# Low halves of the second weights stored in DRAM in the first tile and loaded with the weights later

**Trace summary.** One profiled execution on the slowest core, in us unless ns is written; L12 is line 12 of the kernel. 1 busy time (PEld: TensorE's weight loads), 2 busy tenths in 40 slices (PEclk: granted clock), 3 DMA queues, 4 the chain that ended last, 5 costly groups with the idle time before them and its releaser, 6 DMA issues.

```text
span 2485.4 us, 30339 instructions
## 1 busy us (share of the span) xinstructions
PE 2315.7 (93%) x10216; PEld 1862.1 (75%) x10216; DVE 1737.4 (70%) x3819; ACT 1076.9 (43%) x1597; POOL 1225.1 (49%) x1105
## 2 busy tenths in 40 slices
PE   6588969998999999999999999999999999999999
PEld 5366758877787778877777777877788777877877
DVE  5479736887469775796659875696767966597434
ACT  2234424444354454455435453544544444353333
POOL 2027861377417771377414763177622775147720
PEclk9789989999999999999999999999999999999999
DMA  2543424553357543675347853598626973268843
GB/s 106 201 138 75 75 50 170 157 107 69 73 181 145 90 74 114 174 123 118 73 149 179 115 77 68 176 162 101 81 91 185 127 97 71 75 130 119 101 115 106
DMA packets 160504, 288.13 MB, mean 116 GB/s; under 512 B 49246, under 2 KB 49246, under 8 KB 156766
## 3 DMA queue, kind: packets, MB, share of 16 engines
q1 hardware_dynamic: 127582, 285.61, 52.8%
q0 software_dynamic: 32768, 0.59, 1.0%
HBM read 240.76 MB, written 45.00 MB: 115 GB/s over the span
## 4 chain that ended last, share of the span: by engine, by line
PE 47%; DVE 18%; POOL 18%; issue 10%; ACT 3%; SPq 2%; DMA 1%; ACTq 0%; DVEq 0%; POOLq 0%
POOL routing L1234 18%; PE bank L361 15%; PE bank L363 15%; PE bank L362 15%; PE bank L358 2%; SPq L392 2%; DVE first0L L966 1%; DVE first1L L966 1%; DVE den L818 1%; DVE gate L985 1%; DVE mx L807 1%; DVE seen L927 1%; DVE share L923 1%; DVE second1L L972 1%; DVE same L913 1%
## 5 line engine op out<-in xcount | busy, mean ns | idle before, releaser
L1234 POOL DMA_INDIRECT routing<-share,place x1024 | 1124.6, 1098 | 751.0 <-DVE place L932 390.4
L361 PE MATMUL bank<-zT,first0H 128*128 128x512 f32 x768 | 309.5, 403 | 27.4 <-DVE first0L L966 14.7
L361 PE MATMUL bank<-zT,first1H 128*128 128x512 f32 x768 | 309.5, 403 | 19.3 <-DVE gate L980 12.7
L363 PE MATMUL bank<-zT,first0L 128*128 128x512 f32 x768 | 304.8, 397 | 0.0
L362 PE MATMUL bank<-zT,first0H 128*128 128x512 f32 x768 | 304.8, 397 | 0.0
L363 PE MATMUL bank<-zT,first1L 128*128 128x512 f32 x768 | 304.8, 397 | 0.0
L362 PE MATMUL bank<-zT,first1H 128*128 128x512 f32 x768 | 304.6, 397 | 0.0
L1161 ACT ACTIVATE hid0H<-gate 128x512 fp32r<-128x512 f32 x128 | 80.9, 632 | 433.3 <-PE bank L363 222.7
L1226 POOL TENSOR_TENSOR xt<-xt,bd_row 128x512 f32<-128x512 f32 x32 | 50.2, 1574 | 401.2 <-DVE zn L752 389.1
L1161 ACT ACTIVATE hid1H<-gate 128x512 fp32r<-128x512 f32 x128 | 80.9, 632 | 352.7 <-PE bank L363 185.7
L361 PE MATMUL bank<-second0H,hid0H 128*128 128x512 f32 x512 | 203.1, 397 | 0.0
(11 more groups left out here) (158 smaller groups left out, 4854.4 us busy)
## 6 DMA issues: line engine op xcount, KB each, us to landing
stage<-in_mlp SPq DMA_DIRECT2D x128, 512.0 KB, 7.7
stage<-in_experts SPq DMA_DIRECT2D x256, 256.0 KB, 2.7
routing<-zero SPq DMA_DIRECT2D x64, 512.0 KB, 4.4
stage<-in_mlp SPq DMA_DIRECT2D x128, 256.0 KB
dense<-routing SPq DMA_DIRECT2D x128, 256.0 KB, 3.6
routing<-share,place POOLq DMA_INDIRECT x1024
xt<-in_x SPq DMA_DIRECT2D x32, 256.0 KB, 6.0
plane<-in_wqT SPq DMA_DIRECT2D x8, 1024.0 KB, 7.5
```

The lines of the kernel that those rows point to most:

```text
L361: pe.matmul(o, lH, rH, start=start, stop=False)
L363: return pe.matmul(o, lL, rH, start=False, stop=stop)
L1234: g_.indirect_dma_start(out=table[i], out_offset=bass.IndirectOffsetOnAxis(ap=place[i % 2][:, t, k:k + 1], axis=0), in_=share[i % 2][:, t, ...
```

**Old kernel.**

| what | value |
|---|---|
| time, median of 3 runs | 2487.07 us (2485.87 to 2491.21) |
| the profiled execution: its time, its span | 2486.59 us, 2485.4 us |
| TensorE matmul busy | 2315.7 us (93%) |
| VectorE busy | 1737.4 us (70%) |
| ScalarE busy | 1076.9 us (43%) |
| GpSimd busy | 1225.1 us (49%) |
| moved by DMA | 288.13 MB, 116 GB/s on average |
| packets under 2 KB | 49246 of 160504 |
| granted TensorE clock, mean | 0.977 |

**Reference program.**

```python
x = x + attention(layernorm(x), ctx, ctx)          # 16 heads, 77 context rows
h = layernorm(x)                                   # 2 x 2048 tokens, 512 wide
# product-key retrieval: 4 heads x 8 experts of 2048 for each token
w = einsum('btd,bthkd->bthk', h, down_embed[idx])
w = silu(w) * softmax(scores)
experts = einsum('bthk,bthkd->btd', w, up_embed[idx])
mlp = silu(h @ Wg + bg) * (h @ Wu + bu) @ Wd + bd  # 512 -> 2048 -> 512
x = x + mlp + experts
```

**Patch.** In the first tile (blocks 0 to 31) the second weights are split as before, and each low half is also stored to a DRAM tensor. From the second tile on each block loads the 128 x 512 weights and, beside them, the stored low half into the other half of a buffer of 1024 columns; one ScalarE instruction copies both to fp32r, and VectorE's subtraction is gone. The stage buffers of the second weights are now two of 1024 columns and not three of 512, and the load for block n is issued at the start of block n, not of block n-1. The zeros from which the routing tables are cleared are a tile of 256 columns in place of 512, so that each clear is written in pieces of 1 KB. In the diff the first `split_second` is VectorE's, the second ScalarE's.

```diff
+KEPT = 2
+        second_dram = [nc.dram_tensor(f"second_scratch{i}", (P, D), f32).ap() for i in range(NB)]
...
-        zero = sb("zero", [P, ST])
+        zero = sb("zero", [P, ST // 2])
...
-        stage2 = [sb(f"stage2_{i}", [P, D]) for i in range(STAGES)]
+        stage2 = [sb(f"stage2_{i}", [P, 2 * D]) for i in range(KEPT)]
...
-        second = [(sb(f"second{i}H", [P, D], f32r), sb(f"second{i}L", [P, D], f32r)) for i in range(2)]
+        seconds = [sb(f"second{i}", [P, 2 * D], f32r) for i in range(KEPT)]
+        second = [(w[:, 0:D], w[:, D:2 * D]) for w in seconds]
...
             def clear(i, c):
                 rows = slice(c * NEXP * ST // CLEARS, (c + 1) * NEXP * ST // CLEARS)
-                sp.dma_start(table[i][rows, :].rearrange("(p r n) o -> p r (n o)", p=P, n=ST),
-                             zero[:, :].unsqueeze(1).to_broadcast([P, NEXP // CLEARS // P, ST])
+                sp.dma_start(table[i][rows, :].rearrange("(p r n) o -> p r (n o)", p=P, n=ST // 2),
+                             zero[:, :].unsqueeze(1).to_broadcast([P, 2 * NEXP // CLEARS // P, ST // 2])
                              ).then_inc(zeroed[i % 2], 16)
...
             def fill2(n):
+
                 if n < BLOCKS:
-                    kind, j = ORDER[n]
-                    if n >= STAGES:
-                        sp.wait_ge(second_low, n - STAGES + 1)
+                    (kind, j), nb_, m = ORDER[n], n % NB, n % KEPT
+                    if n >= KEPT:
+                        if n - KEPT < NB:
+                            sp.wait_ge(second_low, n - KEPT + 1)
+                        else:
+                            sp.wait_ge(second_high, n - KEPT + 1)
                     src = mlp[j][:, 2 * D:3 * D] if kind == MLP else exp[j][:, D:2 * D]
-                    sp.dma_start(stage2[n % STAGES][:, :], src).then_inc(stage2_in[n % STAGES], 16)
+                    sp.dma_start(stage2[m][:, 0:D], src).then_inc(stage2_in[m], 16)
+                    if n >= NB:
+                        sp.wait_ge(second_out[m], 16 * (nb_ // KEPT + 1))
+                        sp.dma_start(stage2[m][:, D:2 * D], second_dram[nb_]).then_inc(stage2_in[m], 16)
+
+            def keep2(n):
+                sp.wait_ge(second_low, n + 1)
+                sp.dma_start(second_dram[n], f(second[n % KEPT][1])).then_inc(second_out[n % KEPT], 16)
...
-            fill2(0)
...
                         fill1(n + STAGES)
-                        fill2(n + 1)
+                        if 2 <= n < NB + 2:
+                            keep2(n - 2)
+                        fill2(n)
...
                 if half == 0:
                     pe.wait_ge(hidden_low, n + 1)
-                    pe.wait_ge(second_low, n + 1)
+                    if n < NB:
+                        pe.wait_ge(second_low, n + 1)
+                    else:
+                        pe.wait_ge(second_high, n + 1)
...
             def split_second(n):
-                hi, lo = second[n % 2]
-                v.wait_ge(second_high, n + 1)
-                v.tensor_tensor(lo[:, :], stage2[n % STAGES][:, :], f(hi[:, :]), ALU.subtract).then_inc(second_low, 1)
+                if n < NB:
+                    hi, lo = second[n % 2]
+                    v.wait_ge(second_high, n + 1)
+                    if n >= KEPT:
+                        v.wait_ge(second_out[n % KEPT], 16 * (n // KEPT))
+                    v.tensor_tensor(lo, stage2[n % KEPT][:, 0:D], f(hi), ALU.subtract).then_inc(second_low, 1)
...
             def split_second(n):
-                a.wait_ge(stage2_in[n % STAGES], 16 * (n // STAGES + 1))
+                m, o = n % KEPT, D if n < NB else 2 * D
+                a.wait_ge(stage2_in[m], 16 * (n // KEPT + 1 + max(0, (n - NB) // KEPT + 1)))
                 if n > 1:
                     a.wait_ge(projected, n - 1)
-                a.activation(second[n % 2][0][:, :], stage2[n % STAGES][:, :], ACT.Copy).then_inc(second_high, 1)
+                if NB <= n < NB + KEPT:
+                    a.wait_ge(second_out[m], 16 * (NB // KEPT))
+                a.activation(seconds[m][:, 0:o], stage2[m][:, 0:o], ACT.Copy).then_inc(second_high, 1)
```

More of the change, by code:

```diff
@@ L223, in program @@
         stage1_in = [sem(f"stage1_in{i}") for i in range(STAGES)]
-        stage2_in = [sem(f"stage2_in{i}") for i in range(STAGES)]
+        stage2_in = [sem(f"stage2_in{i}") for i in range(KEPT)]
+        second_out = [sem(f"second_out{i}") for i in range(KEPT)]
         x_in, out_out = [sem(f"x_in{i}") for i in range(3)], [sem(f"out_out{i}") for i in range(3)]
```

**Outcome.** The kernel now needs 2.4% more time.

The kernel takes 2544.18 us (2542.32 to 2557.71, 4 runs) against 2486.47 us before (4 runs, the three above and one more), a ratio of 1.0241 with a 95% interval of 1.0202 to 1.028. The profiled execution has a span of 2541.1 us at a mean granted clock of 0.968 (before 2485.4 us at 0.977).

What follows compares the result with a forecast made beforehand. The prediction took TensorE to set the pace, busy 2315.7 of 2485.4 us, so only waits could be won back. 17 us less and 8 to 9 more gave about 9 us net: 2478 us, range 2448 to 2512.

Steps and rivals of the forecast that it cites:

- VectorE's saved work: TensorE's waits on VectorE, about 62 us from 600 us on, shrink by a quarter to a third: 15 to 20 us less.
- The longer copies on ScalarE: ScalarE's 224 copies, 1.044 us in place of 0.615, stand ahead of the silu: 2 to 4 us more.
- Late low halves: In MLP blocks the added low-half loads, last in the queue, are at times late for ScalarE: 3 to 6 us more.
- The shorter lead: Second weights are asked for one block ahead, not two; named within the late low halves' cost, without its own size.
- Stores in the first tile: VectorE at times stalls until a low half's store, taken as 15.0 us, lands before its buffer is overwritten: 2 to 5 us.
- The sum: Over the whole kernel, 17 us less and 8 to 9 us more: about 9 us net gain.
- The way to the other side: Half-size clears and added loads fill the queue; late second weights hold ScalarE in every tile: about 2515 us; chance of slower 0.36.

**Why the prediction was wrong.**

The main cause: from the second tile on ScalarE waits 204.2 us for the added loads of the low halves, because these are wanted one block after they are asked for, from a queue that GpSimd's scatters slow down. With those loads left out the kernel took 2482.98 us, no slower than the 2487 us of before; with all loads kept and 31 of 32 scatters left out it took 2431.45 us, with a wait of 2.5 us, where the kernel before with the same scatters left out took 2471.6 us.

- **VectorE's saved work is worth 15 to 20 us.** By the prediction TensorE's waits on VectorE, 62.5 us from 600 us on, would shrink by a quarter to a third, since VectorE loses 224 subtractions. The mechanism was right: VectorE's busy time fell by 129.4 us, 1737.4 to 1608.0, and with the low halves not loaded TensorE's waits on VectorE from 600 us on were 46.3 us, 16.2 less. But 11.3 us of waits on ScalarE were new, and the kernel was only 0.18% faster than before (interval 0.39% faster to 0.02% slower), about 4 us. The short lead is paid in that; if its 14 us simply add, an estimate, the saving less the longer copies was about 18 us. With 31 of 32 scatters left out the whole change, its costs taken off, gave 40 us, twice the forecast of this step, and TensorE's waits from 600 us on fell from 60.6 to 36.6 us.

- **The longer copies on ScalarE cost 2 to 4 us.** The size of the copy was right, 1.045 us for 1024 columns. No run measured this cost by itself. It is bounded only together with VectorE's saving: a kernel with all of these copies but without the added loads was no slower than before. That ScalarE matters was right, but through waits, not through work.

- **Late low halves cost 3 to 6 us. This is the step that failed.** The added loads of the stored low halves, asked for one block ahead, were said to be late now and then in MLP blocks. Leaving the loads out took the ratio to the time before from 1.0241 to 0.9982, about 64 us, more than ten times the term; ScalarE had waited 204.2 us for them, in the last expert blocks of a tile as well as in MLP blocks. The reasoning set a block of 9.2 us against median landing times of 7.7 and 2.7 us over the whole span. The medians barely moved with the change, to 7.6 and 3.4 us, while in the stretch of 1325 to 1400 us the median of all stage loads was 14.9 us. The trace of before had the warning: its stage loads landed after 2.3 us at least, 5.6 in the median and 16.3 at most, and the DMA share in 1900 to 2000 us was 0.94 at only 144 GB/s, where 400 to 500 us had 156 GB/s at 0.53. A share near one at a rate that another stretch exceeds at little more than half the share says that packets take longer there, and that added bytes there cost more than elsewhere.

- **The shorter lead.** It was named but got no price of its own. In the kernel before, with two buffers for three, the load asked for one block later and no byte added, it cost 0.55% (0.36% to 0.74%), about 14 us, more than twice the 6 us at the top of the term for late loads. With the load asked for one block sooner again in the kernel after, still into two buffers, 1.1 points of the 2.4 came back, 2525.5 us. Part of the wait moved to the first weights: SyncE then stood 1460 us waiting for ScalarE's copies, ahead of asking for them. Since that stood beside the longer lead, no run gives the longer lead alone.

- **Stores in the first tile cost 2 to 5 us.** The low halves must be in DRAM before VectorE overwrites them two blocks later. These stores cost nothing that shows. VectorE has no wait on a store in the trace of after, and it adds the first tile's result at 499.9 us, against 503.6 before. The 15.0 us that the prediction took for a store are the median of the stores of the output; the stores of the low halves landed after 5.0 us in the median.

- **The sum.** It doesn't add up as written: the middles of the three costs, 3, 4.5 and 3.5 us, make 11 us and not 8 to 9, so 17 less 11 would have left 6 us net. Beside the 64 us of the late loads this is small. The range also ended at 2512 us, below the 2515 us that the prediction itself gave for the way to the other side.

- **The way to the other side: small clears and added loads fill the queue, about 2515 us.** Half right. Late second weights do hold ScalarE, and the time came out 29 us above even that. But the small pieces, alone in the kernel before, cost nothing (ratio 1.0006, interval 0.9994 to 1.0018; a 1 KB packet takes 46 ns in the median, a 2 KB one 84), and the worst stretch, 2200 to 2400 us with 66.8 us of waits, has no clears at all: the last is issued at 1919 us. What the forecast left out are the scatters: with 31 of 32 left out the same bytes and the same pieces gave a kernel of 2431.45 us. The Trainium skill, in "DMA: Bandwidth & Descriptors", section Specifications, asks for at least 512 bytes for full rate; by that 1 KB pieces do no harm, and the run agrees.

How the scatters slow the queue: the 1024 scatters send elements of 4 bytes through a queue of their own, in 32768 packets that take only 1.0% of the engines' time themselves. Yet with them the same 180830 packets of the other queue took 1563 us of each engine, and without most of them 1105 us. The mean of a 4 KB packet fell from 489 to 242 ns at an unchanged median of 159, that of a 2 KB packet from 128 to 99 at a median of 84. So a part of the packets becomes very long, and most don't change. The Trainium skill, in "DMA: Bandwidth & Descriptors", section "Queues, rings and completion order", says that each DMA engine takes turns between its queues and changes over only after a whole packet. The trace has both queues on the same 16 engines, but by turns alone the scatters should cost about the 1.0% that their packets take, an estimate of 25 us; the 458 us of each engine are far more. Whether it is the tiny writes to DRAM, or the way in which GpSimd issues them, or the memory, was not tried and stays open. The two kernels with few scatters also have a GpSimd that is nearly idle (145 us busy in place of 1215), which the comparison can't take apart. Open as well is why the later tiles are worse: at like scattering the share was 0.58 at 115 GB/s from 800 to 900 us and 0.80 at 125 GB/s from 1700 to 1800 us.

The last part of the loss is TensorE's own: it was busy for 19.0 us more with the same 10216 matmuls. In the stretch of 1325 to 1385 us, where it waited again and again and was busy for 47.61 us, the granted clock was 0.89 in the mean, a part of it at 1.2 GHz and the rest at 2.4; at 900 to 1000 us, busy for 99.52 of 100 us, it was 1.00, 2.4 GHz throughout. Over the whole span the clock fell from 0.977 to 0.968, which by these two numbers is worth about 21 us of busy time, an estimate.

**What to carry to other kernels.**

Before work is traded for loads, look for the stretch in which the DMA engines are busiest and move least, and price the loads there, by the landing times of that stretch and not by medians of the span. A buffer removed to make room, with the shorter lead that comes of it, is a cost of its own: here half a per cent. Where scatters of single elements share the engines with loads that an engine waits for, look for more lead or another place in time before bytes are added. Here one block more of lead into the same two buffers gave back less than half of the loss; another place in time was not tried.

**What the runs showed of the hardware.**

With 1024 scatters of 4-byte elements, 1.0% of the engines' time by their own packets, the transfers of another queue took 41% more of the engines' time than with 32 scatters (1563 against 1105 us; before the change 1312 against 919, 43%). A queue over 80% busy moved 142 GB/s in stretches with 1 to 99 packets of scatters, 203 with 100 or more, and 197 in those with neither scatters nor clears. Writing 64 clears of 512 KB in 1 KB pieces in place of 2 KB ones cost no time outside the noise (ratio 1.0006, 0.9994 to 1.0018).
